# Bias columns added per partition and no warm-up ahead of Q in a four-layer graph network

**Profile.** The page is one execution under the profiler, slowest core; times in us unless marked ns, Lnnn a source line. Parts: engine busy times, 40 slices in busy tenths (PEclk is TensorE's granted clock), DMA queues, the critical chain, the costliest instruction groups (busy, mean ns, idle before and its releaser), DMA issues.

```text
span 197.0 us, 2814 instructions
## 1 busy us (share of the span) xinstructions
PE 186.0 (94%) x1015; PEld 132.5 (67%) x1015; DVE 158.7 (81%) x209; ACT 129.7 (66%) x188; POOL 13.5 (7%) x32
## 2 busy tenths in 40 slices
PE   7899999999999998995999998999999999999983
PEld 3499956667677675773776665766777666676671
DVE  5602799989999999769869889999789993995831
ACT  3505489695999866278969369874489961792421
POOL 7803000000000000003300000000000000000000
PEclk9999999999999999999799999999999999999999
DMA  5999999999988667947555924899968999300002
GB/s 147 341 313 375 419 403 423 369 363 383 344 353 336 248 225 261 383 200 231 195 216 195 416 53 188 324 403 348 371 265 319 424 421 378 165 0 0 0 3 80
DMA packets 8424, 53.57 MB, mean 272 GB/s; under 512 B 1334, under 2 KB 1334, under 8 KB 2268
## 3 DMA queue, kind: packets, MB, share of 16 engines
q1 hardware_dynamic: 8412, 53.41, 71.7%
HBM read 53.01 MB, written 0.39 MB: 271 GB/s over the span
## 4 chain that ended last, share of the span: by engine, by line
PE 67%; DVE 26%; issue 2%; ACT 1%; DMA 1%; POOL 0%; DVEq 0%
PE bank L761 44%; DVE w_lo L449 13%; PE bank L817 7%; PE bank L851 4%; DVE a_lo L466 2%; PE bank L1041 2%; PE bank L725 1%; PE bank L1024 1%; PE bank L746 1%; DMA x<-in_x 1%; PE bank L840 1%; PE bank L739 1%; DVE nmax L641 1%; PE bank L981 1%; PE bank L970 1%
## 5 line engine op out<-in xcount | busy, mean ns | idle before, releaser
L449 DVE TENSOR_TENSOR w_lo<-raw,w_hi 128x1024 fp32r<-128x1024 f32 x92 | 107.7, 1227 | 2.9 <-ACT w_hi L310 2.5
L310 ACT ACTIVATE w_hi<-raw 128x1024 fp32r<-128x1024 f32 x92 | 90.5, 1050 | 10.8 <-DMA raw<-in_weights 10.8
L761 PE MATMUL bank<-w_hi,a_hi 128*96 128x512 f32 x176 | 59.7, 404 | 2.1 <-DVE w_lo L449 2.1
L761 PE MATMUL bank<-w_lo,a_hi 128*96 128x512 f32 x176 | 58.3, 396 | 0.0
L761 PE MATMUL bank<-w_hi,a_lo 128*96 128x512 f32 x176 | 56.4, 395 | 0.0
L761 PEld LDWEIGHTS bank<-w_hi,a_lo 128*96 128x96 f32 x176 | 28.6, 163 | 12.4
L761 PEld LDWEIGHTS bank<-w_lo,a_hi 128*96 128x96 f32 x176 | 28.6, 163 | 12.1
L761 PEld LDWEIGHTS bank<-w_hi,a_hi 128*96 128x96 f32 x176 | 27.5, 164 | 13.5 <-DVE w_lo L449 3.3
L329 ACT ACTIVATE a_hi<-bank 128x384 fp32r<-128x384 f32 (+1 forms) x19 | 8.8, 480 | 11.2 <-PE bank L851 5.7
L817 PEld LDWEIGHTS bank<-qk,raw 128*128 128x128 f32 x128 | 14.4, 192 | 0.1
L817 PE MATMUL bank<-qk,raw 128*128 128x96 f32 x128 | 14.4, 275 | 0.0
(11 more groups left out here) (157 smaller groups left out, 142.1 us busy)
## 6 DMA issues: line engine op xcount, KB each, us to landing
raw<-in_weights SPq DMA_DIRECT2D x48, 1024.0 KB, 6.5
raw<-in_weights SPq DMA_DIRECT2D x4, 512.0 KB, 7.2
x<-in_x SPq DMA_DIRECT2D x2, 192.0 KB, 2.7
out_x<-x SPq DMA_DIRECT2D x2, 192.0 KB, 2.1
ev<-in_biases SPq DMA_DIRECT2D x3, 48.0 KB
edges_i<-in_edges SPq DMA_DIRECT2D x1, 19.5 KB, 10.1
bq<-in_bias_q SPq DMA_DIRECT2D x1, 4.0 KB, 9.8
late<-in_edge_rows SPq DMA_DIRECT2D x1, 13.0 KB
```

Of the source, the lines that this page charges most:

```text
L310: a.activation(w_hi[:, s % RING, :], raw[:, u % RAW, c, :], ACT.Copy).then_inc(hi_ready, 1)
L449: v.tensor_tensor(w_lo[:, s % RING, :], raw[:, u % RAW, c, :], w_hi[:, s % RING, :].bitcast(f32), ALU.subtract).then_inc(raw_used[u % RAW], 1)
L761: return t.matmul(psum[banks[j]][0:N, :], lhs[:, slot, k, :], rhs[:, (g0 + k) % RING, hcols(j)], start=start, stop=stop)
```

**Timings so far.**

| what | value |
|---|---|
| time, median of 3 runs | 197.79 us (197.41 to 197.81) |
| the profiled execution's own time | 198.79 us |
| its span | 197.0 us |
| TensorE matmul, busy | 186.0 us (94%) |
| VectorE, busy | 158.7 us (81%) |
| ScalarE, busy | 129.7 us (66%) |
| GpSimd, busy | 13.5 us (7%) |
| mean granted TensorE clock | 0.991 |
| weights' high parts, ScalarE, 92 chunks | 90.5 us, 1050 ns each |
| weights' low parts, VectorE, 92 chunks | 107.7 us, 1227 ns each |
| read from memory | 53.01 MB |

**Task.**

```python
# layer 0, h = relu(layernorm(x)), N = 96, H = 16, D = 64
q = h @ wq.T + bq
k = h @ wk.T + bk
v = h @ wv.T + bv
q2 = (q @ wiq.T + biq).reshape(N, H, D).transpose(1, 0, 2)
k2 = (k @ wik.T + bik).reshape(N, H, D).transpose(1, 0, 2)
v2 = (v @ wiv.T + biv).reshape(N, H, D).transpose(1, 0, 2)
scores = einsum('hnd,hmd->hnm', q2, k2) / 8 + mask[None]   # mask from edges, types, softplus(weights)
out = einsum('hnm,hmd->hnd', softmax(scores), v2)
x = x + out.transpose(1, 0, 2).reshape(N, 1024) @ wo.T + bo
# then a two-layer SAGE, a GCN and a two-layer GCN, each on relu(layernorm(x)) and added to x
```

**Patch.** The 13 matmuls on zeros between the transposes of `h` and Q are gone. The first five units, not two, are loaded in halves, each half with a semaphore. The edge list, the columns of five biases and the edge weights come in one transfer, after unit 1; the rows of biases come after unit 2. The four opening bias matmuls of K, V, Q2 and K2 are gone; their biases are added on VectorE when the transposed result leaves its bank. The scale of the scores moves from ScalarE's copy of Q2 to the addition of the mask. Several `weights_hi` and `weights_lo` counts shift.

```diff
 # transfers
-            for u in range(HALVED):
+            for u in range(RAW):
                 for c, loaded in enumerate((first_loaded[u], raw_loaded[u])):
                     sp.dma_start(raw[:, u, c, :], weights[u, :, c * D:(c + 1) * D]).then_inc(loaded, 16)
-            load(HALVED, HALVED)
-            sp.wait_ge(cleared, 1)
-            for p in (0, 32, 64):
-                sp.dma_start(b_raw[p:p + 12, :], biases).then_inc(biases_loaded, 16)
-            sp.dma_start(edges_i[:, :, :], edges).then_inc(edges_loaded, 16)
-            sp.dma_start(bq[:, :], bias_q).then_inc(bq_loaded, 16)
-            sp.dma_start(rows_i, edge_rows).then_inc(rows_loaded, 16)
-            sp.dma_start(ew[:, :], edge_w.to_broadcast([N, 4])).then_inc(ew_loaded, 16)
-            for r in range(HALVED + 1, RAW):
-                load(r, r)
+                if u == 1:
+                    sp.dma_start(packed_i[:, :], packed).then_inc(packed_loaded, 16)
+                    sp.dma_start(rows_i, edge_rows).then_inc(rows_loaded, 16)
+                if u == 2:
+                    sp.wait_ge(cleared, 1)
+                    for p in (0, 32, 64):
+                        sp.dma_start(b_raw[p:p + 12, :], biases).then_inc(biases_loaded, 16)
 # ScalarE
-            weights_hi(BEFORE[V])
+            weights_hi(BEFORE[K] + 5)
             wide_hi("qT", 1)
             weights_hi(BEFORE[V] + 4)
             copy_out(K)
-            weights_hi(BEFORE[Q2] + 3)
-            acts_hi("kT", 2)
+            weights_hi(BEFORE[Q2] + 4)
+            wide_hi("kT", 2)
...
-            acts_hi("vT", 0)
-            weights_hi(BEFORE[K2] + 5)
+            wide_hi("vT", 0)
             copy_out(Q2)
-            weights_hi(BEFORE[V2] + 4)
-            transposed_out("q2T", 0, q2T, SCALE)
-            transposed_out("q2T", 1, q2T, SCALE)
             weights_hi(BEFORE[V2] + 6)
             copy_out(K2)
-            transposed_out("k2T", 0, k2T)
 # VectorE
+            def biased_out(name, i, tile):
+
+                for j in range(2):
+                    b = wait_full((name, j))
+                    v.tensor_tensor(tile[:, tcols(j), :], tview(b),
+                                    bcols[:, i, tcols(j)].unsqueeze(2).to_broadcast([P, HC, N]), ALU.add)\
+                        .then_inc(drained[b], 1)
...
-            weights_lo(BEFORE[K] + 6)
-            dve.wait_ge(bq_loaded, 16)
+            dve.wait_ge(bias_hi, 1)
+            v.tensor_tensor(b_parts[32:44, :], b_raw[32:44, :], b_parts[32:44, :].bitcast(f32), ALU.subtract)\
+                .then_inc(bias_lo, 1)
+            weights_lo(BEFORE[K] + 2)
+            dve.wait_ge(packed_loaded, 16)
             dve.wait_ge(wide_lo, 2)
-            for j in range(2):
-                b = wait_full((Q, j))
-                v.tensor_tensor(wide[:, tcols(j), :], tview(b), bq[:, tcols(j)].unsqueeze(2).to_broadcast([P, HC, N]),
-                                ALU.add).then_inc(drained[b], 1)
-            weights_lo(BEFORE[K] + 7)
+            biased_out("qT", Q, wide)
+            weights_lo(BEFORE[K] + 5)
             mark_same("eqA", 0)
             mark_same("eqA", 1)
-            weights_lo(BEFORE[K] + 8)
+            weights_lo(BEFORE[K] + 6)
             wide_low("qT", 1)
+            weights_lo(BEFORE[K] + 7)
             mark_same("eqB", 2)
             mark_same("eqB", 3)
             weights_lo(BEFORE[V] + 4)
...
             weights_lo(BEFORE[Q2] + 2)
-            acts_lo("kT", 2)
+            dve.wait_ge(wide_lo, 4)
+            biased_out("kT", K, wide)
+            weights_lo(BEFORE[Q2] + 3)
+            wide_low("kT", 2)
...
-            weights_lo(BEFORE[K2] + 2)
-            acts_lo("vT", 0)
+            weights_lo(BEFORE[K2] + 1)
+            dve.wait_ge(wide_lo, 6)
+            biased_out("vT", V, wide)
...
+            weights_lo(BEFORE[K2] + 3)
+            wide_low("vT", 0)
             weights_lo(BEFORE[K2] + 5)
...
+            weights_lo(BEFORE[V2] + 2)
+            biased_out("q2T", Q2, q2T)
             weights_lo(BEFORE[V2] + 5)
-            transposed_out("k2T", 1, k2T)
+            dve.wait_ge(wide_lo, 8)
+            biased_out("k2T", K2, k2T)
...
-                v.tensor_tensor(S[:, heads, :], tview(b, N), mask[:, :].unsqueeze(1).to_broadcast([N, HC, N]), ALU.add)\
+                v.scalar_tensor_tensor(S[:, heads, :], tview(b, N), SCALE,
+                                       mask[:, :].unsqueeze(1).to_broadcast([N, HC, N]), ALU.mult, ALU.add)\
 # TensorE
-            keep_warm("eqA")
-            first_product(Q)
-            pe.wait_ge(sel_ready, 1)
-            pe.wait_ge(bias_lo, 1)
-            bias(K)
-            product(K, 0, "h0T", end=2, last=False)
+            open_whole(Q)
+            whole(Q, "h0T")
+            product(K, 0, "h0T", end=2, last=False, opens=True)
...
-            bias(V)
-            product(V, 0, "h0T", end=2, last=False)
+            product(V, 0, "h0T", end=2, last=False, opens=True)
...
-            bias(Q2)
-            product(Q2, 1, "qT", end=2, last=False)
+            product(Q2, 1, "qT", end=2, last=False, opens=True)
...
-            bias(K2)
-            product(K2, 2, "kT", end=2, last=False)
+            product(K2, 2, "kT", end=2, last=False, opens=True)
...
             product(K2, 2, "kT", begin=6)
+            pe.wait_ge(sel_ready, 1)
+            pe.wait_ge(bias_lo, 1)
             bias(V2)
```

More of the change, by code:

```diff
@@ L29 @@
 CHUNKS = 2 * UNITS
-HALVED = 2
-WHOLE = 2 * FIRST_UNIT[K]
 BEFORE = {i: 2 * u for i, u in FIRST_UNIT.items()}
+WHOLE = range(BEFORE[Q], BEFORE[K])
+SPLIT = [g for g in range(CHUNKS) if g not in WHOLE]
+SLOT = {g: n for n, g in enumerate(SPLIT)}
 EVENTS = [("h0T", 2), ("eqA", 2), ("eqB", 2), ("voids", 1), ("kT", 2), ("keyA", 2), ("keyB", 1),
@@ L69, with gnn_kernel @@
         HI_COUNT[_name, _j] = len(HI_COUNT) + 1
-FROM_SBUF = {("h0T", 0): 1, ("h0T", 1): 2, ("qT", 0): 3, ("qT", 1): 4}
-def gnn_kernel(nc, x_in, weights, biases, edges, bias_q, edge_rows, edge_w, out):
+FROM_SBUF = {("h0T", 0): 1, ("h0T", 1): 2, ("qT", 0): 3, ("qT", 1): 4, ("kT", 0): 5, ("kT", 1): 6,
+             ("vT", 0): 7, ("vT", 1): 8}
+PACKED = 3 * EC + 5 * KC + 4
+def gnn_kernel(nc, x_in, weights, biases, packed, edge_rows, out):
     f32, f32r, bf16, i32 = mybir.dt.float32, mybir.dt.float32r, mybir.dt.bfloat16, mybir.dt.int32
@@ L123, in gnn_kernel @@
         bcol = sb("bcol", [N, 12])
-        bq = sb("bq", [P, KC])
-        edges_i = sb("edges_i", [P, 3, EC], i32)
+        packed_i = sb("packed_i", [P, PACKED], i32)
+        edges_i = packed_i[:, 0:3 * EC].rearrange("p (n c) -> p n c", n=3)
+        bcols = packed_i[:, 3 * EC:3 * EC + 5 * KC].bitcast(f32).rearrange("p (i k) -> p i k", i=5)
+        ew = packed_i[0:N, 3 * EC + 5 * KC:].bitcast(f32)
         edges_f = sb("edges_f", [P, 3, EC])
@@ L138, in gnn_kernel @@
         no_edge = sb("no_edge", [N, N])
-        ew = sb("ew", [N, 4])
         ews = sb("ews", [N, 4, 4])
@@ L159, in gnn_kernel @@
         x_loaded = [sem(f"x_loaded{j}") for j in range(2)]
-        edges_loaded, biases_loaded, ew_loaded = sem("edges_loaded"), sem("biases_loaded"), sem("ew_loaded")
+        packed_loaded, biases_loaded = sem("packed_loaded"), sem("biases_loaded")
         rows_loaded = sem("rows_loaded")
@@ L163, in gnn_kernel @@
         raw_used = [sem(f"raw_used{r}") for r in range(RAW)]
-        first_loaded = [sem(f"first_loaded{u}") for u in range(HALVED)]
+        first_loaded = [sem(f"first_loaded{u}") for u in range(RAW)]
         hi_ready = sem("hi_ready")
@@ L168, in gnn_kernel @@
         drained = [sem(f"drained{b}") for b in range(8)]
-        bq_loaded = sem("bq_loaded")
         wide_lo = sem("wide_lo")
@@ L276, in _ @@
             g.tensor_scalar(no_edge[:, :], ones[0:N, 0:N], NO_EDGE, 0.0, ALU.mult, ALU.add).then_inc(no_edge_ready, 1)
-            pool.wait_ge(edges_loaded, 16)
-            step(g.tensor_copy(edges_f[:, :, :], edges_i[:, :, :]))
+            pool.wait_ge(packed_loaded, 16)
+            step(g.tensor_copy(edges_f[:, :, :], edges_i))
             step(g.tensor_scalar(src_pair[:, :], src, float(PAIR), 0.0, ALU.mult, ALU.add))
@@ L293, in _ @@
             a = nc.scalar
-            steps, done = [0], [WHOLE]
+            steps, done = [0], [0]
             def step(ins):
@@ L303, in weights_hi @@
                 while done[0] < min(upto, CHUNKS):
-                    s = done[0]
-                    u, c = divmod(s, 2)
-                    if c == 0:
+                    g = done[0]
+                    done[0] += 1
+                    if g in WHOLE:
+                        continue
+                    u, c = divmod(g, 2)
+                    s = SLOT[g]
+                    if u < RAW:
+                        act.wait_ge((first_loaded, raw_loaded)[c][u], 16)
+                    elif c == 0:
                         act.wait_ge(raw_loaded[u % RAW], 16 * (u // RAW + 1))
-                    if s >= WHOLE + RING:
-                        act.wait_ge(ring_free, s - WHOLE - RING + 1)
```

(101 more changed lines are left out.)

**Outcome.** The edit cost 1.4% of the run time.

The changed kernel took 200.8 us (four executions, 200.21 to 201.1) where the kernel before took 197.8 us: a ratio of 1.0141, 95% interval 1.0098 to 1.0183. In a second comparison, on another occasion, the ratio was 1.0069, interval 1.0033 to 1.0105. So it is slower by 0.7 to 1.4%; where the two differ is told under the last experiments. Executions in a slower state, among them one of the changed kernel's ten later ones (202.65 us), stand in no ratio, and the ratios on record differ a little from the quotients of the medians. The profiled execution took 201.1 us, with a span of 199.3 us and a mean granted TensorE clock of 0.982.

What follows compares the result with a forecast made beforehand. VectorE was taken to bound the kernel where the change acts, busy 19.57 of 20 us from 42 to 62 us. Sum: 197.8 - 0.9 + 2.0 = 198.9 us, range 197.5 to 200.2 us.

Steps and rivals of the forecast that it cites:

- 2.0 us of new VectorE work: On VectorE before K2's last split: two bias additions each for K and V, costing 2.0 us with 0.6 us of slack.
- The direction: Whole kernel: slower at a chance of 0.66, against 0.22 for faster and 0.12 for the same.
- the gain at the front: Up to 42 us: earlier transfers start VectorE sooner, of which only 0.9 us is left at 42 us.
- The transfers behind unit 4: At the front: the merged small transfers may bring the units behind unit 4 up to 1 us sooner.
- the order of VectorE: Before 42 us: Q's bias fills an early gap, K's last split follows two more comparisons; only 0.9 us left.
- the warm-up: On TensorE ahead of Q: 2.81 us removed, almost none counted, since K waits for its first split.
- Q2's and K2's additions: On VectorE behind K2's last split, while TensorE finishes K2 and starts V2: should cost nothing.

Runs made afterwards that it cites:

- the last experiments: The kernel before with additions of K and V on VectorE: 0.98% slower; the changed kernel again, unchanged, against the kernel before: 200.58 us, ratio 1.0069.

**Why the prediction was wrong in size.**

The forecast was 198.9 us, 1.1 us slower, as the sum of 2.0 us of new VectorE work and 0.9 us gained at the front. The direction held; the measured time was 200.8 us, 3.0 us slower, and in a second comparison 0.69% (1.4 us) slower. Two terms were wrong: the gain at the front, which was not there, and the clock of TensorE, which stood in the sum at nothing. With the front at nothing the sum is 199.8 us; the last 1.0 us to 200.8 doesn't show on VectorE's path.

**The main cause is the one named: four bias additions, for K and V, on a VectorE that has no slack.** Each pair takes 1.01 us, between 42 and 76 us, where VectorE was busy 33.4 of 34 us before the change. Putting these four operations into the kernel before, with the staging and the splits between that they bring and nothing else of the change, made it slower by 0.98% (0.61 to 1.34%), 1.9 us, though some of that was a lower clock behind a wait of 2.00 us that the new order brought; leaving them out of the changed kernel brought it back to the time of before, a ratio of 0.9981 (0.9950 to 1.0012). From the step at which VectorE waits for TensorE's sums, near 42 us, to the start of K2's tail, the twelve matmuls that wait for K2's last split, the trace of before has 34.13 us and the changed kernel without the additions 34.11; with them, where TensorE kept its full clock in that stretch, it is 35.91 us, and 35.99 with K2's second chunk split earlier. Executions of like clock (0.988 to 0.991) say the same: 198.7 us in the median of seven without the additions, 200.4 of three with them and that earlier split. This term, 2.0 us, was 1.8 to 1.9.

**The step that failed is the front: "I expect only 0.9 us to be left at 42 us".** Nothing was left. VectorE's step stood at 42.26 us before, and at 42.25 and 42.32 us in two profiles of the changed kernel. In two programs that differ from the changed kernel only further on it stood at 41.41 and 41.83 us, but only as the transfers came sooner: counted from the split of K's second unit, it comes after 17.37 us before the change, and after 17.39 to 17.42 in all four. Two things went into that term. The transfers behind unit 4 were to come up to 1 us sooner; the split of K's second unit, the next one, started between 23.99 and 24.92 us in five profiles with the new transfers, and between 24.39 and 24.89 in three with the old ones. The means differ by 0.2 us, less than either spread. And the order of VectorE, which splits K's last two chunks between and behind Q's low part and two comparisons, cost more than I allowed: TensorE waited 1.50 us for the last of them, and VectorE, done with its own work, then 1.72 us for TensorE. Before the change, too, it was TensorE that arrived last at this step (VectorE waited 0.77 us), so VectorE's head start counted only as far as it let TensorE run. With these two chunks split ahead of Q's low part, as before the change, the changed kernel took 198.76 us, a ratio of 1.0004 (0.9978 to 1.0029): the head start was there, about 1.3 us of it, and the order gave it away.

**What the warm-up was worth is open.** Of its 2.81 us I counted almost none, since K would wait for its first split. That wait came (0.66 us), but without the warm-up alone the kernel before took 0.83% (0.50 to 1.15%) less. Its profile doesn't show where: the step near 42 us came 0.43 us sooner, but the transfers came 0.50 us sooner in that execution, which chance can do. Another 1.04 us was a higher clock behind the softmax, and whether the missing warm-up or chance made that is open.

**TensorE's clock was not in the sum.** Here lies, in all likelihood, the rest. The changed kernel holds K2's second chunk back behind V's bias and the mask, so TensorE waits 2.28 us ahead of it. In the first profile the granted clock then fell to 0.50 from 70 to 72 us, and K2's tail began at 78.67 us; in a second profile of the same program, with a wait of 2.27 us, it stayed at 1.00 and the tail began at 78.23. Behind the softmax the two differ again, 4.34 against 2.77 us for twelve matmuls of V2. All in all the spans are 199.3 and 197.7 us. The four executions of the first comparison all had a mean clock of 0.980 to 0.983. Of the kernel before, three of four took 197.41 to 197.81 us there; in the later comparisons its 34 executions at a clock of 0.988 to 0.991 all took 198.56 us or more, and only its 13 at 0.997 or more were at times that short. So the first comparison likely set a kernel at the lower clock beside one at the full clock, and that is the way from 1.4 to 3.0 us. The clocks of the executions of before in that comparison are not all on record, so it is argued, not shown.

That the lower clock goes with the wait, the executions do show. In the three programs whose TensorE waits 2.00 to 2.28 us ahead of a chunk of K2 (the changed kernel, the one with K's last chunks split earlier, the kernel before with the additions), 22 of 33 executions had a mean clock of 0.980 to 0.983; in the four whose longest wait there is 0.87 to 1.55 us none of 73 had, the lowest being 0.988. In time this is the smaller part: in the two profiles 0.44 us at K2's tail, against 1.57 behind the softmax, where the profile of the kernel before has a clock of 0.89 as well. With K2's second chunk split ahead of V's bias, none of seven executions fell under 0.989, and the ratio was 1.0043 (1.0008 to 1.0078), which can't be told from 1.0069 (1.0033 to 1.0105).

**What held:** Q2's and K2's additions, placed behind K2's last split, cost nothing that can be seen. In the second profile the scores end 9.16 us after K2's tail begins, against 9.14 us before the change (87.39 less 78.23, 85.53 less 76.39).

**What to carry to other kernels.**

Work that moves from an engine with waits to the engine that has none is paid almost in full (1.8 to 1.9 of 2.0 us here), however small each piece is: count its pieces up to the next point where the other engine takes over. A head start at the front lasts only if every engine's fixed order lets it through, so after such a change look for pairs of waits in which two engines wait for each other in turn. When two kernels differ by about 1%, compare the granted clock of the executions as well as their times.

**What the runs showed of the hardware.**

One program, with the same wait of TensorE of 2.27 to 2.28 us in both, ran once with the granted clock at 0.50 from 70 to 72 us, the lower of its two levels (1.2 GHz), and at 0.91 in the four microseconds on either side, and once at 1.00 throughout these ten microseconds (2.4 GHz); the spans were 199.3 and 197.7 us. The Trainium skill, "TensorE: Matmul & The Clock Gate", section "Part 1: The HAM clock gate", describes a gate that passes half or full rate, and says that the point of the change at a kernel's start shifts from run to run. The 0.50 here agrees with the half rate, and these two traces differ from run to run in the middle of a kernel.

The five units loaded in halves and the merged small transfers moved the first split by 1.30 us and the one of the next unit by 0.05 us (24.84 against 24.89). From 20.5 to 36 us the DMA engines were fully busy in both kernels, at 416 and 421 GB/s: with the stream full, splitting the transfers brought K's first half unit sooner here and hardly anything behind it.
